# Folding W2 into W1 between the steps of a graph convolution, in a stack of four graph layers

## The edit

Between two steps the value v = W2 h + b2 is needed only as input to W1 and to the adjacency product. The new kernel computes C0 = W1a W2 and C1 = W1b W2 once (W1a and W1b are the halves of W1), both block-diagonal for a pair of batches, and never forms v between the steps. Instead it multiplies h directly by C1 with h as the stationary operand, which gives the messages in node layout (split in high and low parts as before), and adds C0 h and the adjacency product of the messages in one PSUM bank. What b2 contributes is the same for all batches: a term with b1 + W1a b2 in every column plus (W1b b2) times the row sums of the adjacency, computed once into `row_term` with four matmuls. VectorE adds `row_term` from PSUM into SBUF, and ScalarE applies ReLU. The last step uses W2 in the same way (h stationary), and b2 is added by GpSimd to the residual X beforehand. Thirteen groups for a block become eight; the layer normalisation pieces keep their group numbers.

The diff, cut to its core:

```diff
@@ -212,6 +212,11 @@
         w_dup = ex[0:D, 0, :].rearrange("p (j c k) -> p j c k", j=4, c=2)
         whT = sc[:, 0:2, :]
 
+        pT_flat = pT_all[:, :, :, :, :].rearrange("p u h t n -> p (u h t) n")
+        c_bd = pT_flat[:, 0, 0:2 * P].rearrange("p (j c) -> p j c", j=2)
+        row_term = pT_flat[:, 1, :]
+        b2_rows, b2_mat = pT_flat[:, 2, 0:P], pT_flat[:, 2, P:2 * P]
+        b_step = pT_flat[:, 3, 0:1]
         vT_sb = [ex[:, s, :] for s in range(SLOTS)]
         eT_sb = [sc[:, s, :] for s in range(SLOTS)]
         hT_sb = [pr[:, s, :] for s in range(SLOTS)]
...
@@ -383,10 +392,10 @@
         n_norm = [sem(f"n_norm{k}") for k in range(4)]
         n_pool = sem("n_pool")
 
-        N_W0, N_WTS = 4 + 4, 6
+        N_W0, N_WTS = 4 + 5, 6
         CB = B // CHUNKS
         STEPS = 3
-        GROUPS0 = 1 + 4 * STEPS
+        GROUPS0 = 4 + 2 * (STEPS - 1)
 
         def squares(c):
             return G[:, c * T * CB * D:(c + 1) * T * CB * D].rearrange("p (t c) -> p t c", t=T)
...
@@ -467,6 +476,7 @@
         def _(pool):
             nc.gpsimd.memset(ident[:, :], 0.0).then_inc(s_idp, 1)
             nc.gpsimd.memset(w_bd[:, :, :], 0.0).then_inc(s_bd0, 1)
+            nc.gpsimd.memset(c_bd, 0.0).then_inc(s_bd0, 1)
             nc.gpsimd.memset(w3_bd[:, :], 0.0).then_inc(s_u0, 1)
             nc.gpsimd.memset(u_st[:, :], 0.0).then_inc(s_u0, 1)
             nc.gpsimd.memset(eps_c[:, :], LN_EPS).then_inc(s_u0, 1)
...
@@ -480,13 +490,20 @@
             for i in range(B // 2 // SLOTS):
                 for s in range(SLOTS):
                     vs = V[:, :, (SLOTS * i + s) * 2 * D:(SLOTS * i + s + 1) * 2 * D]
-                    value_wait(pool, s_l0_pe[s], GROUPS0 * i - 3)
+                    value_wait(pool, s_l0_pe[s], GROUPS0 * i - 1)
                     if i > 0:
 
                         pool.tensor_copy(v_hi[s][:, :, :], vs).then_inc(s_l0_sthi[s], 1)
                     pool.wait_ge(s_l0_sthi[s], i + 1)
                     pool.tensor_tensor(v_lo[s][:, :, :], vs, v_hi[s][:, :, :].bitcast(F32),
                                        ALU.subtract).then_inc(s_l0_stage[s], 1)
+                if i == 0:
+                    pool.wait_ge(s_x, 16 * T)
+                    pool.wait_ge(s_w0, 16 * N_W0)
+                    for t in range(T):
+                        xt = X[:, t, :].rearrange("p (b d) -> p b d", b=B)
+                        pool.tensor_tensor(xt, xt, gT2[:, 0:D].unsqueeze(1).to_broadcast([P, B, D]),
+                                           ALU.add).then_inc(s_xb2, 1)
 
             pool.wait_ge(s_wts, 16 * N_WTS)
             pool.wait_ge(s_u0, 3)
...
@@ -540,7 +557,7 @@
             stage_batch(0)
 
             for s in range(SLOTS):
-                pool.wait_ge(s_l0_pe[s], GROUPS0 * (B // 2 // SLOTS) - 3)
+                pool.wait_ge(s_l0_pe[s], GROUPS0 * (B // 2 // SLOTS) - 1)
             for t in range(T):
                 blk = AT[:, t, t * P:(t + 1) * P]
                 pool.tensor_tensor(blk, blk, ident[:, :], ALU.add).then_inc(s_at2, 1)
...
@@ -585,6 +602,8 @@
                 act.dma_start(b1_col[c * D:(c + 1) * D, :], b1.rearrange("(p a) -> p a", a=1)).then_inc(s_w0, 16)
                 act.dma_start(b2_col[c * D:(c + 1) * D, :], b2.rearrange("(p a) -> p a", a=1)).then_inc(s_w0, 16)
 
+            act.dma_start(gT2[:, 0:D], b2.partition_broadcast(P)).then_inc(s_w0, 16)
+
             for mt in range(T):
                 act.wait_ge(s_at_pe, mt + 1)
                 nc.scalar.copy(AT[:, mt, :], banks[mt][:, :]).then_inc(s_at, 1)
...
@@ -594,9 +613,14 @@
                 nc.scalar.copy(whT[:, h, :], banks[5 + h][:, :]).then_inc(s_whT, 1)
 
 
+            act.wait_ge(s_w0, 16 * N_W0)
+            act.activation(b2_mat, ident[:, :], ACT.Identity, bias=b2_col[:, 0:1], scale=0.0).then_inc(s_b2rows, 1)
             act.wait_ge(s_iv, 16)
             for s in range(SLOTS):
                 act.copy(v_hi[s][:, :, :], V[:, :, s * 2 * D:(s + 1) * 2 * D]).then_inc(s_l0_sthi[s], 1)
+
+            act.wait_ge(s_c_pe, 1)
+            act.copy(b2_rows, banks[1][:, 0:P]).then_inc(s_b2rows, 1)
 
             def square(j, c):
                 act.wait_ge(s_centered, j * CHUNKS + c + 1)
...
@@ -610,26 +634,29 @@
 
             for i in range(B // 2 // SLOTS):
                 for g in range(GROUPS0 - 1):
-                    step = (g - 1) % 4
                     for s in range(SLOTS):
-                        value = g > 0 and step == 3
-                        if s % 2 and not value:
+                        bank = banks[2 * s + g % 2]
+                        if g < 3 and s % 2:
+                            continue
+                        if g in (4, 6):
+                            act.wait_ge(s_l0_sum, SLOTS * ((STEPS - 1) * i + (g - 4) // 2) + s + 1)
+                            act.activation(hT_sb[s], vT_sb[s], ACT.Relu).then_inc(s_l0_ev[s], 1)
                             continue
                         act.wait_ge(s_l0_pe[s], GROUPS0 * i + g + 1)
-                        bank = banks[2 * s + g % 2]
                         if g == 0:
                             act.copy(vT_sb[s], bank[:, :]).then_inc(s_l0_ev[s], 1)
-                        elif step == 0:
+                        elif g == 1:
                             act.copy(eT_sb[s], bank[:, :]).then_inc(s_l0_ev[s], 1)
-                        elif step == 1:
+                        elif g == 2:
                             act.activation(hT_sb[s], bank[:, :], ACT.Relu, bias=b1_col[:, 0:1])\
-                               .then_inc(s_l0_ev[s], 1)
-                        elif step == 2:
-                            act.activation(vT_sb[s], bank[:, :], ACT.Identity, bias=b2_col[:, 0:1])\
                                .then_inc(s_l0_ev[s], 1)
                         else:
                             act.copy(v_hi[s][:, :, :], bank[:, :].rearrange("p (t c) -> p t c", t=T))\
                                .then_inc(s_l0_hi[s], 1)
+                    if i == 0 and g == 0:
+                        act.wait_ge(s_c_pe, 2)
+                        act.wait_ge(s_c, 5)
+                        act.activation(row_term, banks[7][:, :], ACT.Identity, bias=b_step).then_inc(s_b2rows, 1)
                     if i == 0 and g == 1:
 
                         act.wait_ge(s_deg, 1)
...
@@ -839,14 +866,19 @@
                 mm = transpose(banks[4][:, j * D:(j + 1) * D], w_dup[:, j, :, :].rearrange("p c k -> p (c k)"), D)
             mm.then_inc(s_wdup_pe, 1)
             pe.wait_ge(s_bd, 8)
+            pe.wait_ge(s_at_hi, T)
+            pe.matmul(banks[3][:, 0:2 * D].rearrange("p (j c) -> p j c", j=2),
+                      w_dup[:, 2, :, :].rearrange("p c k -> p (c k)"), w_bd[0:D, 0:2, 0:D], start=True, stop=True)
+            pe.matmul(banks[3][:, P:P + 1], w_bd[:, 0, :], b2_col[:, :], start=True, stop=True)
+            pe.wait_ge(s_b2rows, 1)
+            pe.matmul(banks[1][:, 0:P], b2_mat, w_bd[:, 1, :], start=True, stop=True).then_inc(s_c_pe, 1)
             pe.wait_ge(s_m, 2)
-            pe.wait_ge(s_at_hi, T)
             pe.wait_ge(s_at_lo, T)
 
-            def split_product(bank, s):
+            def split_product(bank, s, fresh=True):
 
                 for m in range(T):
-                    pe.matmul(bank[:, :], v_hi[s][:, m, :], AT_hi[:, m, :], start=(m == 0), stop=False)
+                    pe.matmul(bank[:, :], v_hi[s][:, m, :], AT_hi[:, m, :], start=(fresh and m == 0), stop=False)
                     pe.matmul(bank[:, :], v_hi[s][:, m, :], AT_lo[:, m, :], start=False, stop=False)
                     mm = pe.matmul(bank[:, :], v_lo[s][:, m, :], AT_hi[:, m, :], start=False, stop=(m == T - 1))
                 return mm
...
@@ -855,35 +887,46 @@
             pe.wait_ge(s_iv, 16)
             for i in range(B // 2 // SLOTS):
                 for g in range(GROUPS0):
-                    step = (g - 1) % 4
                     for s in range(SLOTS):
                         bank = banks[2 * s + g % 2]
+                        if g in (4, 6):
+                            pe.matmul(bank[:, :], c_bd[:, 0, :], hT_sb[s], start=True, stop=False)
                         value_wait(pe, s_l0_ev[s], GROUPS0 * i + g)
                         if g == 0:
                             for t in range(T):
                                 c = (SLOTS * i + s) * 2 * D
                                 mm = transpose(bank[:, t * P:(t + 1) * P], V[:, t, c:c + 2 * D])
-                        elif step == 0:
-
-                            if g == 1:
-                                pe.wait_ge(s_l0_stage[s], i + 1)
+                        elif g == 1:
+                            if (i, s) == (0, SLOTS - 1):
+                                pe.wait_ge(s_b2rows, 3)
+                            pe.wait_ge(s_l0_stage[s], i + 1)
                             mm = split_product(bank, s)
-                        elif step == 1:
+                        elif g == 2:
```

(55 more changed lines are left out.)

## What the kernel has to compute

```python
def _L0_gnn_ref(causal_vars, adj_matrix, intervention_value, W1, b1, W2, b2, intervention_idx):
    MAX_STEPS = 3
    v = causal_vars.at[:, intervention_idx].set(intervention_value)
    for _ in range(MAX_STEPS):
        effects = jnp.einsum('nm,bmd->bnd', adj_matrix, v)
        h = jnp.concatenate([v, effects], axis=-1)
        h = jax.nn.relu(jnp.einsum('bnk,dk->bnd', h, W1) + b1)
        v = jnp.einsum('bnk,dk->bnd', h, W2) + b2
    return v

x = _layernorm(x + _L0_gnn_ref(x, adj, ...), axis=-1)   # graph convolution
x = _layernorm(x + _L1_gnn_ref(x, adj, ...), axis=-1)   # 8 attention heads, then an outer one
x = _layernorm(x + _L2_gnn_ref(x, adj, ...), axis=-1)   # propagation with normalised adjacency
x = _layernorm(x + _L3_gnn_ref(x, adj, ...), axis=-1)   # additive attention
```

## Baseline

| | |
|---|---|
| median of three runs | 1467.03 us |
| profiled execution, its own time | 1468.59 us |
| its span | 1466.8 us |
| mean granted TensorE clock | 0.989 |
| TensorE busy | 1366.8 us (93%) |
| VectorE busy | 1169.0 us (80%) |
| ScalarE busy | 1045.5 us (71%) |
| GpSimd busy | 434.1 us (30%) |

### Its profile

The page is one execution under the profiler, slowest core; times in us unless marked ns, Lnnn a source line. Parts: engine busy times, 40 slices in busy tenths (PEclk is TensorE's granted clock), DMA queues, the critical chain, the costliest instruction groups (busy, mean ns, idle before and its releaser), DMA issues. The chain is left out here.

```text
span 1466.8 us, 25755 instructions
## 1 busy us (share of the span) xinstructions
PE 1366.8 (93%) x7605; PEld 745.9 (51%) x7605; DVE 1169.0 (80%) x2615; ACT 1045.5 (71%) x2479; POOL 434.1 (30%) x1089
## 2 busy tenths in 40 slices
PE   5999989999999999999999999999999999999875
PEld 5675644445545555545454545454545554554453
DVE  3324389998898989898989898989898889987654
ACT  3212278888877888788878887888788878886533
POOL 1030034343333332333233323333234323331200
PEclk9999999999999999999999999999999999999998
DMA  8100000000000000001000100001000100010000
GB/s 151 21 1 0 0 8 23 16 23 16 16 16 23 15 23 23 9 23 30 23 9 16 38 16 16 15 23 30 8 23 9 44 9 15 16 38 15 23 8 22
DMA packets 44345, 31.29 MB, mean 21 GB/s; under 512 B 31904, under 2 KB 33440, under 8 KB 44208
## 3 DMA queue, kind: packets, MB, share of 16 engines
q1 hardware_dynamic: 42224, 28.99, 7.4%
q10 hardware_dynamic: 1984, 0.66, 0.2%
HBM read 27.24 MB, written 2.39 MB: 20 GB/s over the span
## 5 line engine op out<-in xcount | busy, mean ns | idle before, releaser
L746 ACT ACTIVATE pr<-ex,ng 128x512 f32<-128x512 f32 x576 | 411.8, 719 | 178.4 <-POOL ng L566 145.2
L1312 DVE CUSTOM_DVE_ANT_0 sc<-bank,A 128x512 f32<-128x512 f32 x576 | 373.3, 685 | 104.9 <-PE bank L946 87.4
L1367 DVE SCALAR_TENSOR_TENSOR ex<-sc 128x512 f32<-128x512 f32 x576 | 371.6, 686 | 0.0
L712 ACT COPY pT_all<-bank 128x512 f32<-128x512 f32 x640 | 338.8, 581 | 25.3 <-PE bank L815 25.0
L815 PE MATMUL bank<-ident,pr 128*128 128x128 f32 x2560 | 347.2, 278 | 9.6 <-ACT pT_all L712 9.5
L815 PEld LDWEIGHTS bank<-ident,pr 128*128 128x128 f32 x2560 | 275.8, 141 | 130.8 <-issue 111.6
L561 POOL TENSOR_SCALAR pb<-mx 128x2 f32<-128x2 f32 x288 | 139.7, 485 | 676.0 <-DVE mx L1312 642.9
L1071 PE MATMUL bank<-pT_all,xd 128*64 128x512 f32 x1024 | 262.1, 611 | 0.0
L942 PEld LDWEIGHTS bank<-x_st_all,hr 64*128 64x128 f32 x512 | 47.7, 183 | 221.7 <-issue 151.7
L942 PE MATMUL bank<-x_st_all,hr 64*128 64x512 f32 x512 | 127.8, 495 | 24.3 <-DVE mx L1312 24.2
L562 POOL TENSOR_SCALAR pn<-mx 128x2 f32<-128x2 f32 x288 | 144.6, 502 | 0.0
(11 more groups left out here) (183 smaller groups left out, 1677.2 us busy)
## 6 DMA issues: line engine op xcount, KB each, us to landing
hb<-rc_rows SPq DMA_DIRECT2D x128, 128.0 KB, 2.9
ed_bc<-ed_rows SPq DMA_DIRECT2D x16, 256.0 KB, 3.4
G<-in_x_dram SPq DMA_DIRECT2D x4, 512.0 KB, 9.2
X<-in_x_dram SPq DMA_DIRECT2D x4, 512.0 KB, 6.8
out_dram<-X SPq DMA_DIRECT2D x32, 64.0 KB, 1.9
A<-in_adj_dram SPq DMA_DIRECT2D x4, 256.0 KB, 4.9
rc_rows<-rrow SPq DMA_DIRECT2D x64, 4.0 KB
v_st_all<-in_L_gnn_Wh_dram ACTq DMA_DIRECT2D x4, 128.0 KB, 5.9
```

The lines of the kernel that those rows point to most:

```text
L712: act.copy(pT_all[:, n % 2, h, :, tq * P:(tq + 1) * P], banks[2 + h][:, :].rearrange("p (m c) -> p m c", m=T)).then_inc(h_pt, 1)
L746: act.activation(pr[:, 2 * f + h, :], (sc if kind(j) == "L" else ex)[:, 2 * f + h, :], ACT.Exp, bias=ng2[:, f, h:h + 1], scale=GROW if kin ...
L1312: dve.tensor_tensor_reduce(sc[:, 2 * f + h, :], banks[h][:, :], A[:, t, :], 1.0, LOWEST, ALU.mult, ALU.max, mx2[:, f, h:h + 1]).then_inc(h ...
L1367: dve.scalar_tensor_tensor(out=ex[:, 2 * f + h, :], in0=sc[:, 2 * f + h, :], scalar=0.0, in1=sc[:, 2 * f + h, :], op0=ALU.is_equal, op1=AL ...
```

## Forecast, written ahead of the run

The prediction took TensorE to bound the graph convolution in the first 177 us. Its terms, 23 - 4.3 - 0.5 - 2 + 1.5, gave 18 us saved, so 1449 us, between 1441 and 1457 us.

## Measured

Run time went down by 1.7%.

The changed kernel takes 1443.1 us, the median of four executions (1442.72 to 1445.43), against 1467.93 us for the kernel before beside it: a ratio of 0.9834, with a 95% interval of 0.982 to 0.9848, so 24.8 us less. A second comparison of the same pair gave 1442.9 and 1468.33 us, again 0.9834 (0.9821 to 0.9847). The profiled execution took 1445.43 us, with a span of 1443.2 us.

What follows compares the result with a forecast made beforehand.

Steps and rivals of the forecast that it cites:

- The net work: Graph convolution on TensorE: matmul and transpose rounds dropped less products added, a saving of 11.6 us per four pairs, 23 for eight.
- The stall: TensorE at 120 to 130 us, 7.57 us busy, clock 0.83: a longer group can cover it, 1.5 us gained.
- The start: Added preparation: about 0.5 us of folding and about 4.3 us for four more 512-column products.
- rank-one term: Four more 512-column products: 3.4 us at full clock, about 4.3 because the clock is low just there.
- The end: Second chunk's normalisation comes behind the last group on VectorE, in front of the first attention operands: about 2 us lost.
- strongest counter-case: Sum, ReLU and product chain opens gaps in most groups, lower clock some 25 us more; near 1474 us; chance of slower 0.03.

## Afterwards

### Why the prediction was right in direction and too small in size

**The main cause, shown.** The kernel took 1443.1 us in place of 1467.93 because TensorE's work bounds the graph convolution, and the change takes work from it. From the first W1 product to the end of the convolution TensorE's timeline is 106.66 us long in place of 139.57; of the 32.9 us between them 24.7 are work and 8.2 come from stalls that went. Sixteen extra 512-column products added to the changed kernel, with no further eviction or group, cost 13.6 us on TensorE, 0.85 us each, and the whole kernel took 12.2 us more by the ratios. So TensorE's work in that stretch is not hidden behind something else, and work removed there is time removed.

**The net work: right, and 0.75 us a block too low.** The prediction said that folding and the direct products save 11.6 us for a block of four pairs, 23 us for two: 30.0 us of W1 products, W2 products and transposes leave, 6.9 us of products with C0 and 11.5 us of 128-column products come. The first block, free of other effects, measured 12.35 us, so 24.7 for two. The direct products (128 columns each, with the activation as the stationary operand) cost 0.223 us each where 0.24 was taken, 10.7 us for three rounds. How much of this is the direct layout was measured: with the folding kept and the direct products replaced by a product and transposes, the kernel took 1453.26 us, 8.5 us more by the ratios and 10.4 us more on TensorE. Six rounds at 1.61 us are 9.7 us, so of the 24.7 us of net work 15 are the folding's.

A 512-column fp32 product costs 0.857 us at the full level of the clock, and an fp32r one 0.233. The Trainium skill, "FP8 and Floating Point Precision", section "TensorE Precision Notes", counts four passes for true fp32. By that, an estimate for 512 columns at one column per clock of 2.4 GHz is 0.853 us, and the trace agrees with its 0.857.

**The stall: mechanism right, size wrong.** The prediction saw one stall at 120 to 130 us, where TensorE was busy for 7.57 of 10 us at a clock of 0.83, and counted 1.5 us of it as gained. This is the term that was mis-sized most. These two numbers by themselves are 2.4 us of idle and 1.7 us of lost clock, 4.1 us, and a second stall of the kind at 140 to 160 us (9.14 and 8.88 us busy of 10, clock 0.83 in the latter) was not counted. There were two such stalls, of 2.33 and 1.98 us, with a short wait of 0.23 beside them, all in the second block: VectorE had a centring of 2.7 us, and the second time a normalisation of 2.3 us, queued in front of the low parts, behind a group of transposes that lasts only 1.7 us. Behind each stall TensorE ran on without a gap but at a granted clock of 0.61 and 0.65 in the next 4 us. The second block therefore gained 20.56 us, 8.2 us more than the first: 4.5 us of idle and 3.7 us of other loss, most of it the low clock (two windows of 10 us at 0.83 lose 3.4 us, 3.0 of them in 4 us at 0.61 and 4 us at 0.65). That this is no property of the new algorithm is shown by the kernel before with only the two normalisation pieces moved one group later: its second block took 73.07 us in place of 80.32, its clock stayed at 1.00 where it had been 0.61 and 0.65, and the kernel took 0.996 of its former time (0.9945 to 0.9975). In the new kernel the group that covers a centring is 3.57 us long, and the product with C0 in front of the adjacency product needs no low part, so the same pieces under their old group numbers open no wait.

The Trainium skill, "TensorE: Matmul & The Clock Gate", section "HAM oscillation — how this bites in real kernels", describes idle gaps that send the array to its lower clock so that the work behind them runs slow; the trace agrees with the direction, with 0.61 behind 2.33 us of idle and 0.65 behind 1.98. The same page of the Trainium skill, section "Loop structure matters more than you think", counts an eviction by VectorE as harmless to the clock. In the kernel before it was not so where VectorE had a centring of 2.7 us or a normalisation of 2.3 us queued in front of the eviction.

**The start: too small.** The prediction put 0.5 us for folding and 4.3 us for the four matmuls of the rank-one term. The measured cost up to the first W1 product is 7.73 us. The rank-one term is 3.59 us. The first transposes start 3.66 us later, and are 0.85 us slower, at a granted clock of 0.50 where it was 0.64; 0.37 us comes back in the adjacency product. In another profiled execution of the same changed kernel the transposes started 1.1 us earlier and the rank-one term took 4.14 us, so single pieces of the start vary by some 1 us from one execution to the next. The folding's own matmuls end at about 23 us; what TensorE waited for was VectorE, which makes the five folding copies in front of two copies that TensorE needs next (2.46 us of wait). With those five copies moved behind, TensorE waited 0.51 us for a landing instead, the first transposes started at 21.98 us (21.76 in the kernel before), and the convolution ended 2.4 us earlier than the changed kernel's on the same chip, about 2 us of it by the edit. How much of that reaches the end of the kernel is not settled: it was 1.3 us by the medians and 2.2 by the ratios, with intervals that overlap. I had counted the folding by its matmuls, and it was its place in VectorE's order that cost.

**The end: right in kind.** The second normalisation now comes behind the last group on VectorE. It was put at 2 us and cost 1.06 (4.07 us to 5.13 us from the filling matmuls behind the convolution to the first feature product of the heads). The filling matmuls and the transposes of the first batch go on beside it; that they make the difference to 2 us was not tested.

**The sum.** Predicted: 23 + 1.5 - 4.8 - 2 = 17.7 us, rounded to 18. Measured on TensorE: 24.7 + 8.2 - 7.7 - 1.1 = 24.1 us; the attention stages, which start their own work behind it, differed by 0.5 us in the two profiles. The forecast of 1449 us stood 6 us above the 1443.1 us measured, as the terms give 6.4: the stall alone is 6.7 us, the net work 1.7 and the end 0.9 on the same side, the start 2.9 on the other. The start's error ran against the other three, which is luck and not a merit of the sum: 1443.1 lies within the stated 1441 to 1457 us, near its lower end. The strongest counter-case, that the chain of sum, ReLU and product would open gaps and lower the clock, did not come about: TensorE has no wait from 26 to 151 us, and its clock is 1.00 from 30 us to the end of the convolution.

### What to carry to other kernels

Where one engine is busy throughout a stretch, count the work that a change adds and removes by start-to-start spacings, and then look for each idle gap in that stretch by itself: a gap can cost its length and the slow clock behind it, and a change of group lengths can close it, or one moved instruction can. Before counting a new piece of preparation by its own duration, see what stands behind it in the program order of every engine that it uses. In this kernel a side task of VectorE cost nothing beside a long group of TensorE, and a stall beside the shortest.

### What the runs showed of the hardware

- Gaps of 2.33 and 1.98 us on TensorE were followed by 4 us at a granted clock of 0.61 and 0.65, and with the VectorE work that caused them moved away the clock stayed at 1.00. The low clock cost about three quarters of what the gaps did (3.1 us beside 4.1).
- An fp32 product of 128 columns with its own stationary operand costs 0.223 us each in a row of sixteen, 4% above a quarter of the 0.857 us of one with 512 columns (0.214): in such a row, loading 128 new columns for each of them is hidden nearly in full. In the one such group of the kernel before, at a clock of 1.00, eight of them took 1.98 us (15.08 to 17.06 us), 0.25 each.
- The attention stages behind the convolution, whose instructions are the same in all of these kernels, took between 1284.3 and 1288.4 us in the eight profiled executions. So differences below some 2 us in the first part are hard to find again in the total, and the marks inside the trace are the better measure.
